# Key/query and value parts of the last image's blocks at two different places

## The edit

`LATE` holds eleven blocks of the last image: 13, 15, ... 33. When they come in the passes of image 7, they give keys and queries only (`gives_values` is false there). After all 288 blocks come 11 more visits: the same blocks of x are loaded and split again and give values only (`gives_kq` is false). They run beside the last image's stages, one behind the energies, seven beside the exponentials, one behind the sums and two beside the transposes, and alternate between the two buffers of x, as that image's first blocks do beside the softmax in front. In the last image no value is loaded into the ring until the last of these stores has landed, where six loads were issued ahead of block 1's place. The semaphore counts follow through `values_ahead` and `kq_ahead`. The loops of TensorE, ScalarE and VectorE get the same `beside` line, which is shown once.

```diff
@@ -57,6 +59,8 @@
     YR = 2 * R
     NY = H // YR
     KQ_PIECES = 10
+    LATE = [PASS_FIRST + 1 + 2 * j for j in range(PASS_FIRST - 1)]
+    VISITS = B * NB + len(LATE)
     assert H == W and NB * BP == H * W and UNITS % SLOTS == 0 and PASS_FIRST + PER_CT * CT == NB
     assert 6 * RW <= (HALF - 1) * R * P and 3 * KT * BP == HALF * R * P and CT % 2 == 0 and NCH == 12 and NG % 2 == 0 and HELD % KQ_PIECES == 0
 
@@ -183,13 +187,31 @@
             return [PASS_FIRST + i] if rest == 0 and 0 <= i < NB - PASS_FIRST else []
 
 
+        def place(n):
+            return divmod(n, NB) if n < B * NB else (B - 1, LATE[n - B * NB])
+
+        def gives_values(n):
+            return n >= B * NB or n < (B - 1) * NB or n % NB not in LATE
+
+        def gives_kq(n):
+            return n < B * NB
+
+
+        values_ahead, kq_ahead = [0], [0]
+        for n in range(VISITS):
+            values_ahead.append(values_ahead[n] + gives_values(n))
+            kq_ahead.append(kq_ahead[n] + gives_kq(n))
+
+        def beside_softmax(b):
+            return PASS_FIRST if b + 1 < B else len(LATE)
+
         def slot(n):
             b, i = divmod(n, NB)
             return n % 2 if b == 0 or i < PASS_FIRST else 0
 
         had, has_next, uses = {}, {}, {}
         for p in range(2):
-            those = [n for n in range(B * NB) if slot(n) == p]
+            those = [n for n in range(VISITS) if slot(n) == p]
             for j, n in enumerate(those):
                 had[n] = those[j - 1] if j else -1
                 has_next[n] = those[j + 1] if j + 1 < len(those) else None
@@ -205,12 +227,12 @@
         @block_.sync
         def _(sp):
             def load_x(n):
-                b, i = divmod(n, NB)
+                b, i = place(n)
                 sp.wait_ge(x_hi_done, had[n] + 1)
                 sp.wait_ge(x_lo_done, had[n] + 1)
-                if i == 1 and b:
-
-                    sp.wait_ge(att_mm, (b - 1) * UNITS)
+                if n % NB == 1 and n > NB:
+
+                    sp.wait_ge(att_mm, (n // NB - 1) * UNITS)
                 sp.dma_start(x_in[slot(n)],
                              x[b].rearrange("(t p) h w -> p t (h w)", p=P)[:, :, i * BP:(i + 1) * BP]
                              ).then_inc(x_loaded[slot(n)], 16)
@@ -222,15 +244,17 @@
                     load_x(behind)
 
             def store_values(n):
-                b, i = divmod(n, NB)
+                b, i = place(n)
+                if not gives_values(n):
+                    return
                 for t in range(2):
-                    sp.wait_ge(v_kept[t], n + 1)
+                    sp.wait_ge(v_kept[t], values_ahead[n + 1])
                     sp.dma_start(values[b].rearrange("t n c -> n t c")[i * BP + t * P:i * BP + (t + 1) * P, :, :],
                                  v_out[t][:, :].rearrange("p (t c) -> p t c", t=CT)).then_inc(v_stored[t], 16)
 
             def store_kq(n):
                 b, i = divmod(n, NB)
-                if b and i < HELD:
+                if gives_kq(n) and b and i < HELD:
                     sp.wait_ge(kq_kept, n + 1)
                     sp.dma_start(keys_queries[b, :, i * BP:(i + 1) * BP], kq_out[:, :]).then_inc(kq_stored, 16)
 
@@ -293,35 +317,38 @@
                 first = b * UNITS
 
                 def block(i):
-                    if more:
+                    if i < beside_softmax(b):
                         load_next_x(next_n + i)
                         store_values(next_n + i)
                         store_kq(next_n + i)
 
-                if more:
-                    load_x(next_n + 1)
+                load_x(next_n + 1)
                 if b:
 
                     for r in range(NY):
                         landed(b - 1, CT - 1, r)
                         load_y(b, 0, r)
                 block(0)
-                for t in range(2):
-                    sp.wait_ge(v_stored[t], (b + 1) * NB * 16)
+                if more:
+                    for t in range(2):
+                        sp.wait_ge(v_stored[t], values_ahead[next_n] * 16)
 
                 sp.wait_ge(e_row_mm, (b + 1) * NG)
                 sp.wait_ge(e_col_mm, (b + 1) * NG)
-                for m in range(HALF):
-                    load_values(first + m)
+                if more:
+                    for m in range(HALF):
+                        load_values(first + m)
                 for i in range(1, PASS_FIRST):
                     block(i)
                     for r in range(2 * i - 2, min(2 * i, NY)):
                         load_y(b, 1, r)
-                if more:
-
-                    sp.wait_ge(v_mm[1], next_n + PASS_FIRST)
-                    sp.wait_ge(kq_mm, next_n + PASS_FIRST)
-                for m in range(HALF, AHEAD):
+
+                sp.wait_ge(v_mm[1], values_ahead[next_n + beside_softmax(b)])
+                sp.wait_ge(kq_mm, kq_ahead[next_n + beside_softmax(b)])
+                if not more:
+                    for t in range(2):
+                        sp.wait_ge(v_stored[t], values_ahead[VISITS] * 16)
+                for m in range(HALF if more else 0, AHEAD):
                     load_values(first + m)
                 for k in range(UNITS):
                     ct, u = divmod(k, 2 * NU)
@@ -361,9 +388,9 @@
                 p = slot(n)
                 pe.wait_ge(x_hi_done, n + 1)
                 pe.wait_ge(x_lo_done, n + 1)
-                for t in range(2):
+                for t in range(2 if gives_values(n) else 0):
                     at = slice(t * P, (t + 1) * P)
-                    pe.wait_ge(v_kept[t], n)
+                    pe.wait_ge(v_kept[t], values_ahead[n])
                     i = 0
                     for k in range(KT):
                         for v, w in ((x_hi, w_hi), (x_hi, w_lo), (x_lo, w_hi)):
@@ -371,6 +398,8 @@
                                                   start=(i == 0), stop=(i == 3 * KT - 1))
                             i += 1
                     mm.then_inc(v_mm[t], 1)
+                if not gives_kq(n):
+                    return
                 pe.wait_ge(kq_kept, max(n - 1, 0))
                 i = 0
                 for k in range(KT):
@@ -475,18 +504,25 @@
             def split(n):
                 p = slot(n)
                 act.wait_ge(x_loaded[p], uses[n] * 16)
-                act.wait_ge(v_mm[1], had[n] + 1)
-                act.wait_ge(kq_mm, had[n] + 1)
+                act.wait_ge(v_mm[1], values_ahead[had[n] + 1])
+                act.wait_ge(kq_mm, kq_ahead[had[n] + 1])
                 nc.scalar.activation(x_hi[p], x_in[p], ACT.Copy).then_inc(x_hi_done, 1)
 
             def block(n):
-                b, i = divmod(n, NB)
-                more = n + 1 < B * NB
+                more = n + 1 < VISITS
                 if more and slot(n + 1) != slot(n):
                     split(n + 1)
-                act.wait_ge(v_mm[0], n + 1)
-                act.wait_ge(v_stored[0], n * 16)
-                nc.scalar.activation(v_out[0][:, :], ps[:, V_BANK, 0:C], ACT.Copy).then_inc(v_kept[0], 1)
+                if gives_values(n):
+                    act.wait_ge(v_mm[0], values_ahead[n + 1])
+                    act.wait_ge(v_stored[0], values_ahead[n] * 16)
+                    nc.scalar.activation(v_out[0][:, :], ps[:, V_BANK, 0:C], ACT.Copy).then_inc(v_kept[0], 1)
+                if gives_kq(n):
+                    keep_kq(n)
+                if more and slot(n + 1) == slot(n):
+                    split(n + 1)
+
+            def keep_kq(n):
+                b, i = divmod(n, NB)
                 act.wait_ge(kq_mm, n + 1)
                 if b and i < HELD:
                     kq = kq_out[:, :]
@@ -499,8 +535,6 @@
                             act.wait_ge(out_stored[r], ((b - 1) * CT + CT - 1) * 16)
                 nc.scalar.activation(kq, ps[:, KQ_BANK + n % 2, 0:BP],
                                      ACT.Identity, bias=bkq[:, 0:1], scale=1.0).then_inc(kq_kept, 1)
-                if more and slot(n + 1) == slot(n):
-                    split(n + 1)
 
             def lay_keys(b, g):
                 p, at = g % 2, b * NG + g
@@ -582,17 +616,18 @@
             def split(n):
                 p = slot(n)
                 dve.wait_ge(x_hi_done, n + 1)
-                dve.wait_ge(v_mm[1], had[n] + 1)
-                dve.wait_ge(kq_mm, had[n] + 1)
+                dve.wait_ge(v_mm[1], values_ahead[had[n] + 1])
+                dve.wait_ge(kq_mm, kq_ahead[had[n] + 1])
                 nc.vector.tensor_tensor(x_lo[p], x_in[p], x_hi[p].bitcast(F32),
                                         ALU.subtract).then_inc(x_lo_done, 1)
 
             def block(n):
-                if n + 1 < B * NB and slot(n + 1) != slot(n):
+                if n + 1 < VISITS and slot(n + 1) != slot(n):
                     split(n + 1)
-                dve.wait_ge(v_mm[1], n + 1)
-                dve.wait_ge(v_stored[1], n * 16)
-                nc.vector.tensor_copy(v_out[1][:, :], ps[:, V_BANK + 1, 0:C]).then_inc(v_kept[1], 1)
+                if gives_values(n):
```

(9 more changed lines are left out.)

## What the kernel has to compute

```python
q = jnp.einsum('oc,bchw->bohw', Wq, x) + bq[None, :, None, None]
k = jnp.einsum('oc,bchw->bohw', Wk, x) + bk[None, :, None, None]
v = jnp.einsum('oc,bchw->bohw', Wv, x) + bv[None, :, None, None]
e_h = jnp.einsum('bchw,bcgw->bhwg', q, k)
e_h = jnp.where(eye[None], NEG_INF, e_h)      # eye over h and g
e_w = jnp.einsum('bchw,bchv->bhwv', q, k)
attn = jax.nn.softmax(jnp.concatenate([e_h, e_w], axis=-1), axis=-1)
a_h = attn[..., :H]
a_w = attn[..., H:]
out_h = jnp.einsum('bcgw,bhwg->bchw', v, a_h)
out_w = jnp.einsum('bchv,bhwv->bchw', v, a_w)
return gamma[0] * (out_h + out_w) + x
```

## The kernel as it stood

| What | Value |
|---|---|
| time, median of 3 runs (lowest to highest) | 4258.83 us (4252.74 to 4310.52) |
| the profiled execution's own time | 4283.95 us |
| its span in the trace | 4281.7 us |
| TensorE matmul (PE) busy | 4070.6 us, 95% |
| VectorE (DVE) busy | 2072.9 us, 48% |
| ScalarE (ACT) busy | 1090.8 us, 25% |
| GpSimd (POOL) busy | 777.7 us, 18% |
| HBM traffic | 632.92 MB read, 329.52 MB written, 225 GB/s |
| split of x into its high part, ScalarE, mean of one | 1053 ns |
| split of x into its low part, VectorE, mean of one | 1272 ns |
| load of a block of x, 512 KB, median from issue to landing | 6.7 us |
| store of a value part, 256 KB, the same | 3.7 us |

### Its profile

The page is one execution under the profiler, slowest core; times in us unless marked ns, Lnnn a source line. Parts: engine busy times, 40 slices in busy tenths (PEclk is TensorE's granted clock), DMA queues, the critical chain, the costliest instruction groups (busy, mean ns, idle before and its releaser), DMA issues.

```text
span 4281.7 us, 68010 instructions
## 1 busy us (share of the span) xinstructions
PE 4070.6 (95%) x27296; PEld 3736.1 (87%) x27296; DVE 2072.9 (48%) x3220; ACT 1090.8 (25%) x1731; POOL 777.7 (18%) x588
## 2 busy tenths in 40 slices
PE   8999999999999999999999999999999999995999
PEld 6888888988898888888889898888988888895999
DVE  2256444664447533474445743466444754447333
ACT  2254111531116211251113411153111621125000
POOL 0035000530007100170003600044000620007000
PEclk9999999999999999999999999999999999997555
DMA  5535899659996599856997589965899659982674
GB/s 185 154 104 186 249 275 273 222 164 277 266 278 213 162 274 274 262 182 203 277 274 221 173 249 276 281 213 173 260 279 274 223 152 282 271 265 99 195 230 164
DMA packets 1002371, 966.99 MB, mean 226 GB/s; under 512 B 55760, under 2 KB 820560, under 8 KB 1002064
## 3 DMA queue, kind: packets, MB, share of 16 engines
q1 hardware_dynamic: 1002064, 962.66, 75.3%
HBM read 632.92 MB, written 329.52 MB: 225 GB/s over the span
## 4 chain that ended last, share of the span: by engine, by line
PE 72%; DMA 13%; DVE 6%; SPq 4%; ACT 2%; issue 2%; POOL 1%; POOLq 0%; DVEq 0%; ACTq 0%
PE ps L370 30%; PE ps L434 27%; DMA x_in<-x_dram 12%; PE ps L378 7%; PE ps L395 3%; PE ps L402 3%; SPq L261 2%; ACT x_hi L480 2%; DVE x_lo L587 2%; DVE e_col L638 1%; DVE e_col L646 1%; SPq L264 1%; DVE sums L658 1%; DVE sums L655 1%; PE ps L424 1%
## 5 line engine op out<-in xcount | busy, mean ns | idle before, releaser
L370 PE MATMUL ps<-w_hi,x_hi 128*128 128x512 f32 x1824 | 760.1, 417 | 15.2 <-DVE x_lo L587 15.2
L595 DVE COPY v_out<-ps 128x512 f32<-128x512 f32 x288 | 198.9, 691 | 1111.1 <-PE ps L370 1111.1
L370 PE MATMUL ps<-w_lo,x_hi 128*128 128x512 f32 x1824 | 736.6, 404 | 0.0
L370 PE MATMUL ps<-w_hi,x_lo 128*128 128x512 f32 x1824 | 735.8, 403 | 0.0
L658 DVE SCALAR_TENSOR_TENSOR sums<-ps,gamma_bv,sums 128x384 f32<-128x384 f32 x768 | 453.1, 614 | 328.0 <-PE ps L434 325.0
L434 PE MATMUL ps<-e_row,ring_a 96*128 96x96 f32 x4096 | 550.6, 300 | 43.9 <-DVE sums L658 36.3
L434 PEld LDWEIGHTS ps<-e_row,ring_a 96*128 96x128 f32 x4096 | 538.9, 216 | 48.7 <-issue 48.4
L655 DVE TENSOR_TENSOR sums<-ps,sums 128x384 f32<-128x384 f32 x768 | 409.8, 555 | 341.7 <-PE ps L434 338.7
L489 ACT ACTIVATE v_out<-ps 128x512 f32<-128x512 f32 x288 | 171.4, 595 | 1483.2 <-PE ps L370 1483.0
L434 PE MATMUL ps<-e_col,ring_a 96*128 96x96 f32 x4096 | 530.2, 294 | 11.3 <-DVE sums L658 8.9
L434 PEld LDWEIGHTS ps<-e_col,ring_a 96*128 96x128 f32 x4096 | 522.7, 211 | 13.2 <-issue 13.1
(11 more groups left out here) (68 smaller groups left out, 5449.5 us busy)
## 6 DMA issues: line engine op xcount, KB each, us to landing
ring_a<-values SPq DMA_DIRECT2D x1024, 192.0 KB, 4.5
values<-v_out SPq DMA_DIRECT2D x576, 256.0 KB, 3.7
sums<-x_dram SPq DMA_DIRECT2D x384, 384.0 KB, 5.9
out_dram<-sums SPq DMA_DIRECT2D x384, 384.0 KB, 4.3
x_in<-x_dram SPq DMA_DIRECT2D x228, 512.0 KB, 6.7
ring_b<-values SPq DMA_DIRECT2D x512, 192.0 KB, 4.7
ring_a<-x_dram SPq DMA_DIRECT2D x60, 512.0 KB, 5.3
keys_queries<-kq_out SPq DMA_DIRECT2D x210, 128.0 KB, 3.7
```

Of the source, the lines that this page charges most:

```text
L370: mm = nc.tensor.matmul(ps[:, V_BANK + t, 0:C], v[p][:, k, at], w[:, k, :], start=(i == 0), stop=(i == 3 * KT - 1))
L595: nc.vector.tensor_copy(v_out[1][:, :], ps[:, V_BANK + 1, 0:C]).then_inc(v_kept[1], 1)
```

## Expected

The prediction took TensorE to bound image 7's passes, and VectorE and GpSimd the last softmax. Its terms, -30 us in the passes and +12 in the softmax, gave -18 us, about 4240 us, 8 times in 10 between 4195 and 4280.

## Measured

New time over old: 1.0099, so slower.

The kernel became slightly slower. Over 20 runs each, the median is 4291.0 us (4261.6 to 4333.1) after and 4281.2 us (4219.5 to 4310.5) before. The ratio of the two is 1.0099, with a 95% interval of 1.0064 to 1.0134. That ratio uses only runs within 1.5% of each kernel's fastest (10 of the 20 before, 18 of the 20 after), and so it lies higher than that of the medians, 1.0023.

What follows compares the result with a forecast made beforehand.

Steps and rivals of the forecast that it cites:

- The passes, forecast 30 us shorter: Image 7's passes: 11 us from a thin block to the next block in place of 14, a gain of about 30 us.
- The softmax, forecast 12 us longer: Last image's softmax: 85 us with the value parts beside it, against 73 before, so plus 12 us.
- The last passes, forecast unchanged at clock 0.50: Image 8's passes: start after transposes alone, as before, so left at 332 us and clock 0.50.
- The forecast's other case: Last passes: the fuller softmax carries the full clock into them, transfers still take 237 us, kernel near 4145 us.
- The way to end slower: Image 7's passes: full clock lost for 8 us of attention after each of eleven thin blocks, kernel about 4310 us.

## Review

### Why the prediction was wrong

**What happened, and the main cause.** The change took 60 us of value matmuls out of image 7's passes, and those passes became longer, 378.9 us instead of 363.4. A thin block, one that gives keys and queries only, is over long before the next block of x, asked for when it starts or up to 3 us later, can land: the load takes 8.1 us in the mean. VectorE then stands at the split of that x in front of the attention results, TensorE stops behind each of the eleven thin blocks for 2.9 to 8.0 us, and its clock falls to half and stays there for 5 to 8 us after it works again. With the load issued four units of attention earlier, and nothing else changed, the same passes took 326.0 us; with the key/query-only blocks in the passes, but without the value parts beside the last softmax, they took 376.2. Those value parts added 21.9 us to the softmax. Together that is 37 us. The medians are only 10 us apart, because a run is some 46 us shorter when the full clock is kept into the last passes. The runs of each kernel lie in two groups of mean granted clock and of time; by these 13 of the 20 runs after did so, and 9 of the 20 before; among the runs that kept it the kernel after is 43 us slower, among the others 29.

**The passes, forecast 30 us shorter.** This is the step that failed. The forecast had the right resource, a single x_in whose load takes some 8 us, and put the price at 11 us from a thin block to the next block, for the load and the 2.3 us of the split. It was 16.1 us in the mean of eleven: 1.7 until the load was issued, 8.1 for the load, 2.3 for the split, 0.6 until VectorE had freed a bank, and 3.4 for the 16 matmuls that were left. The forecast took the wait to run beside the attention matmuls, but a quarter of them (16 of 64) can't pass it, as VectorE's order and the four banks tie them to the split. And it left out the clock: 16 such matmuls took 1.95 us at full clock and 3.70 behind a wait, and the value part behind them also began at half clock. The passes took 353.1 us, 26 less, when filler matmuls whose results nobody reads kept TensorE busy through most of the wait and the late load itself stayed. Even without the wait the term would have been too large. With the load of x issued early in both kernels the passes took 339.0 us without thin blocks and 326.0 with them, so thinning is worth 13 us there, where the DMA engines are 98 to 99% busy.

**The softmax, forecast 12 us longer.** It was 21.9 us longer (93.7 against 71.8). The forecast took the softmax in front, 107 us, and subtracted twelve key/query parts and one value part, 22.5 us. In that softmax the parts do lie on the chain of waits (61.6% of it in value parts, 14.7% in key/query parts), so it holds while TensorE is the limit. Without them TensorE is busy for 82.3 of 93.7 us, and beside the exponentials the chain goes through GpSimd. What counts then are the four value parts that stay on the chain, 23.5 us, and the 6.5 us that GpSimd's subtractions lose to VectorE's splits. Of these 30 us some 8 are paid for by time that was lost before: TensorE stood 4.2 us behind the sums, where a value part runs now, and the first transposes ran at half clock, 1.49 us for eight instead of 0.82. This last sum is worked out from the two profiles and was not tested by a run.

**The last passes, forecast unchanged at clock 0.50.** They were 281.3 us in this profile, not the 327.5 of the kernel before. The argument was that they begin behind transposes as before. They do, behind the same wait of 1 us in both kernels, and the clock was at 1.00 ahead of that wait in both, which the mean of 0.67 over the whole softmax of the kernel before had hidden. Yet the clock fell there in one profile and held in the other. With eight filler matmuls (512 columns, results that nobody reads) in that gap, the kernel before held the clock, its last passes took 278.4 us, and its median went from 4282.3 to 4244.5 us, that of its own runs which kept the clock without fillers. So the gain needs none of the change's value parts. Nor do they secure it: with the change and the earlier load of x the clock fell in the profile, and the last passes took 327.4 us. Over all runs without fillers in that gap, sorted into the two groups by their mean clock, or by their time where no clock was recorded, the clock was kept in 21 of 40 with the value parts beside the softmax and in 31 of 84 without; whether they make it likelier is open. That this pair of profiles came out equal is luck. The forecast's other case, full clock to the end and 237 us, did not come either, as the ring of values runs dry after some 55 us and the clock goes with it. What decides between the two outcomes of one and the same gap was not tested.

**The way to end slower.** The forecast named the loss of the full clock behind the thin blocks and gave 4310 us for it. That loss was there, but through TensorE standing still and not through a lack of value parts. Attention matmuls alone held the full clock for 55 us.

**The total.** 4291.0 us (20 runs) lies outside 4195 to 4280. The passes alone missed by 45 us (30 shorter forecast, 15.5 longer found), the softmax by 10. The forecast was also held against one median of three runs (4258.8 us), where 20 runs give 4281.2: part of the gap to 4240 is the baseline's own spread, and 18 us below 4281.2 would have been inside the range. The forecast had the sign wrong all the same.

### What to carry to other kernels

When work is taken out of a pipelined loop, look for the transfer that was hidden behind it: a request issued when a long part starts is late once the part is short. Ask for it when its buffer comes free. Then look at what stands behind the wait in the order of each engine, because an in-order VectorE that waits for one thing stops TensorE on another, and a TensorE that stops pays twice, in idle time and in clock.

Compare stages, not one pair of spans. Here two spans agreed within 1 us, with 37 us lost and 46 won between them; the 37 belong to the change, and the 46 to a gap that ends either way in both kernels. Look at each run's mean clock, too: where the times of one kernel lie in two groups, compare group with group.

### What the runs showed that was not expected

A short wait can cost the clock for hundreds of microseconds. The kernel before around the start of its last passes, as windows and as TensorE's timeline:

```profile
3945.00:3950.00 5.00, 3.48 (x36) 2.81 (x34) 4.71 (x8) 1.73 (x4) 0.15 (x1) 1.00 0.00 0
3950.00:3955.00 5.00, 4.71 (x22) 4.74 (x23) 1.24 (x2) 0.00 (x0) 0.00 (x0) 0.53 0.17 45
```

```profile
3948.37 0.91 PE L424 MATMUL ps<-ident,e_col 96*96 96x96 f32 x8 [0.23 <-DVE e_col L646]
3950.29 1.94 PE L434 MATMUL ps<-e_col,ring_a 96*128 96x96 f32 x8 [1.01 <-DVE e_col L646]
```

and in the kernel after, whose clock stays at 1.00 there and is lost some 57 us later:

```profile
3995.20 0.91 PE L453 MATMUL ps<-ident,e_col 96*96 96x96 f32 x8 [0.23 <-DVE e_col L681]
3997.12 2.11 PE L463 MATMUL ps<-e_col,ring_a 96*128 96x96 f32 x17 [1.02 <-DVE e_col L681]
...
4054.98 3.30 PE L463 MATMUL ps<-e_col,ring_a 96*128 96x96 f32 x14 [1.38 <-DMA ring_a<-values]
```

Waits of 1.01, 1.38 and 0.80 us (the last in the kernel before with fillers) were each followed by a clock of 0.50 to the end of the kernel, some 220 to 330 us, though TensorE was busy nearly all the time. Not every such wait does it: one of 0.9 us at 3616 in image 7's passes of the kernel before left the clock at 1.00. So attention matmuls of 96 columns, whose weight loads are busy as long as they are (PEld and PE both 327.5 us), keep a full clock that they find, but in the last passes of none of the seven profiles did they bring it back. The value parts of 512 columns bring it back each time in image 7's passes, and so did the transposes in the last softmax of the kernel before (0.50 until 3925, 1.00 from 3930). And the full clock ends itself here: at 180 matmuls in 20 us the attention uses up the values that lie ready faster than transfers at 310 to 343 GB/s replace them, until TensorE has to wait.
